# Sixteen attention heads and a ternary feed-forward: separate instruction orders for even and odd heads

### What is the reference?

```python
q_hk = (hidden_q @ Wq.T).reshape(Bv, Sv, H, K)          # group A
q_big = jnp.einsum('bshk,hkq->bshq', q_hk, w_kc_q)      # groups B, 384 wide
q_big = _apply_rope(q_big, sin_q[...], cos_q[...])      # POOL, DVE, ACT
q_r = jnp.einsum('bshq,hqr->bhsr', q_big, W_qr)         # group C, 64 wide
k_r = jnp.einsum('bld,hdr->bhlr', kv_r, W_kr)           # groups K, two heads at once
scores = jnp.einsum('bhsr,bhlr->bhsl', q_r, k_r)        # score 0..7
attn = jax.nn.softmax(scores, axis=-1)                  # max, exp, high, low
ctx_c = jnp.einsum('bhsl,bld->bhsd', attn, kv_r)        # group V
ctx_lat = jnp.einsum('bhsd,hkd->bhsk', ctx_c, w_kc_kv)  # M and O, with Wo
x = x + ctx @ Wo.T
# feed-forward: weights rounded to -1, 0, 1 by their mean absolute value ("abs")
```

### Which lines change?

Even and odd heads get lists of their own on PE, ACT, DVE and SP. The lists of the first and last period change in places. No instruction is added or taken away; A and V products are cut into more parts, which issue the same matmuls and only allow other items between them. The core of the diff, for the middle heads:

```diff
-PE_ORDER = (
-    ("K", 1, 0), ("score", 0), ("K", 1, 1), part(0, 1, A0), ("score", 1), ("B", 0, 0, "next"), ("B", 0, 1, "next"),
-    ("B", 0, 2, "next"), part(0, 2, V1), ("score", 2), part(1, 2, V1), ("score", 3), ("O", 1, 0, "last"),
...
-    ("score", 7), ("O", 0, 0), part(0, 3, C1), part(1, 3, C1), ("O", 0, 1), ("O", 0, 2), ("O", 0, 3), part(2, 3, C1),
+EVEN_PE = (
+    ("K", 1, 0), ("score", 0), part(0, 4, A0), part(1, 4, A0), part(2, 4, A0), ("K", 1, 1), part(3, 4, A0),
+    ("score", 1), ("B", 0, 0, "next"), ("B", 0, 1, "next"), ("B", 0, 2, "next"), part(0, 8, V1), part(1, 8, V1),
+    part(2, 8, V1), part(3, 8, V1), part(4, 8, V1), part(5, 8, V1), ("score", 2), part(6, 8, V1), part(7, 8, V1),
...
+    part(7, 8, V0), ("score", 6), ("score", 7), ("O", 0, 0), ("O", 0, 1), ("O", 0, 2), ("O", 0, 3), part(0, 3, C1),
+    part(1, 3, C1), part(2, 3, C1),
+ODD_PE = (
...
+    ("O", 1, 1, "last"), ("O", 1, 2, "last"), part(0, 4, A1), part(1, 4, A1), ("O", 1, 3, "last"), part(2, 4, A1),
...
+    ("K", 0, 0, "next"), part(4, 8, V0), ("K", 0, 1, "next"), part(5, 8, V0), ("B", 1, 2, "next"), part(6, 8, V0),
...
-ACT_ORDER = (
-    ("high", 7, "last"), ("K", 1, 0), A0, ("K", 1, 1), ("exp", 0), ("high", 0), ("exp", 1), ("high", 1),
-    ("B", 0, 2, "next"), V1, ("exp", 2), ("high", 2), ("double", 1, "last"), ("exp", 3), ("high", 3), A1, ("M",),
-    ("exp", 4), ("high", 4), ("abs", 2), ("abs", 0), C0, ("exp", 5), ("high", 5), ("K", 0, 0, "next"),
-    ("K", 0, 1, "next"), ("B", 1, 2, "next"), ("double", 0, "next"), V0, ("abs", 1), ("exp", 6), ("high", 6),
+EVEN_ACT = (
...
+    ("B", 0, 2, "next"), V1, ("exp", 2), ("high", 2), ("exp", 3), ("double", 1, "last"), ("high", 3), A1, ("abs", 2),
+    ("M",), ("exp", 4), ("high", 4), C0, ("exp", 5), ("high", 5), ("B", 1, 2, "next"), ("double", 0, "next"), V0,
+    ("exp", 6), ("high", 6), ("exp", 7), C1,
+ODD_ACT = (
...
+    ("high", 2), ("exp", 3), ("high", 3), ("double", 1, "last"), A1, ("M",), ("abs", 0), ("exp", 4), C0, ("high", 4),
+    ("exp", 5), ("high", 5), ("K", 0, 0, "next"), ("K", 0, 1, "next"), ("B", 1, 2, "next"), V0, ("double", 0, "next"),
+    ("exp", 6), ("high", 6), ("abs", 1), ("exp", 7), C1,
-DVE_ORDER = (
-    ("low", 7, "last"), ("K", 1, 0), ("max", 0), A0, ("K", 1, 1), ("max", 1), ("low", 0), ("B", 0, 0, "next"),
...
-    ("K", 0, 1, "next"), ("B", 1, 2, "next"), V0, ("max", 6), ("O", 0, 0), ("max", 7), ("O", 0, 1), ("low", 6),
+EVEN_DVE = (
+    ("low", 7, "last"), ("K", 1, 0), A0, ("max", 0), ("K", 1, 1), ("max", 1), ("low", 0), ("B", 0, 0, "next"),
...
+    ("max", 6), ("O", 0, 0), ("max", 7), ("low", 6), ("O", 0, 1), ("O", 0, 2), ("O", 0, 3), C1,
+ODD_DVE = (
+    ("low", 7, "last"), ("max", 0), A0, ("max", 1), ("low", 0), ("B", 0, 0, "next"), ("B", 0, 1, "next"), ("low", 1),
...
-SP_ORDER = (
-    ("pair",), ("turn", 7, "last"), ("lot", WRK), ("turn", 0), ("lot", WVO), ("chunk", 0), ("turn", 1), ("turn", 2),
-    ("turn", 3), ("lot", WQ), ("turn", 4), ("chunk", 1), ("turn", 5), ("turn", 6), ("lot", WC),
+EVEN_SP = (
+    ("turn", 7, "last"), ("lot", 2), ("lot", 3), ("chunk", 0), ("turn", 0), ("turn", 1), ("turn", 2), ("turn", 3),
+    ("turn", 4), ("turn", 5), ("lot", 0), ("turn", 6), ("lot", 1),
+ODD_SP = (
+    ("turn", 7, "last"), ("lot", 2), ("pair",), ("turn", 0), ("lot", 3), ("chunk", 0), ("turn", 1), ("turn", 2),
+    ("turn", 3), ("turn", 4), ("chunk", 1), ("lot", 0), ("turn", 5), ("lot", 1), ("turn", 6),
```

And in the last two periods (the first period's lists have `low 6` and the C1 group moved in the same way as `EVEN_DVE` and `EVEN_PE`):

```diff
 LATE_SP = (
...
-    ("turn", 3), ("raw", 0, 1), ("raw", 1, 0), ("raw", 1, 1), ("raw", 2, 0), ("raw", 2, 1), ("raw", 3, 0),
-    ("turn", 4), ("turn", 5), ("turn", 6), ("raw", 3, 1),
+    ("turn", 3), ("raw", 0, 1), ("raw", 1, 0), ("raw", 1, 1), ("raw", 2, 0), ("turn", 4), ("raw", 2, 1),
+    ("raw", 3, 0), ("turn", 5), ("raw", 3, 1), ("turn", 6),
 LAST_DVE = (
-    ("low", 7, "last"), ("max", 0), ("sum",), ("max", 1), ("G",), ("low", 0), ("low", 1), ("max", 2), V1, ("low", 2),
-    ("O", 1, 0, "last"), ("max", 3), ("max", 4), ("O", 1, 2, "last"), ("O", 1, 3, "last"), ("low", 3), ("low", 4),
+    ("max", 0), ("low", 7, "last"), ("sum",), ("max", 1), ("G",), ("low", 0), ("low", 1), ("max", 2), V1, ("low", 2),
+    ("max", 3), ("O", 1, 0, "last"), ("max", 4), ("O", 1, 2, "last"), ("low", 3), ("O", 1, 3, "last"),
...
```

More of the change, by code:

```diff
@@ L78 @@
 SIN_BY_POOL = ((0, 2), (1, 2))
-PE_ORDER = (
-    ("K", 1, 0), ("score", 0), ("K", 1, 1), part(0, 1, A0), ("score", 1), ("B", 0, 0, "next"), ("B", 0, 1, "next"),
-    ("B", 0, 2, "next"), part(0, 2, V1), ("score", 2), part(1, 2, V1), ("score", 3), ("O", 1, 0, "last"),
[L82 to L85, removed]
-    ("score", 7), ("O", 0, 0), part(0, 3, C1), part(1, 3, C1), ("O", 0, 1), ("O", 0, 2), ("O", 0, 3), part(2, 3, C1),
-)
@@ L88 @@
-ACT_ORDER = (
+EVEN_PE = (
+    ("K", 1, 0), ("score", 0), part(0, 4, A0), part(1, 4, A0), part(2, 4, A0), ("K", 1, 1), part(3, 4, A0),
+    ("score", 1), ("B", 0, 0, "next"), ("B", 0, 1, "next"), ("B", 0, 2, "next"), part(0, 8, V1), part(1, 8, V1),
+    part(2, 8, V1), part(3, 8, V1), part(4, 8, V1), part(5, 8, V1), ("score", 2), part(6, 8, V1), part(7, 8, V1),
+    ("score", 3), ("O", 1, 0, "last"), ("O", 1, 1, "last"), ("O", 1, 2, "last"), ("O", 1, 3, "last"), part(0, 4, A1),
+    part(1, 4, A1), part(2, 4, A1), part(3, 4, A1), ("score", 4), ("M",), part(0, 3, C0), part(1, 3, C0),
+    ("B", 1, 0, "next"), part(2, 3, C0), ("B", 1, 1, "next"), ("score", 5), part(0, 8, V0), part(1, 8, V0),
+    part(2, 8, V0), part(3, 8, V0), part(4, 8, V0), ("B", 1, 2, "next"), part(5, 8, V0), part(6, 8, V0),
+    part(7, 8, V0), ("score", 6), ("score", 7), ("O", 0, 0), ("O", 0, 1), ("O", 0, 2), ("O", 0, 3), part(0, 3, C1),
+    part(1, 3, C1), part(2, 3, C1),
+)
@@ new lines @@
+ODD_PE = (
+    ("score", 0), part(0, 4, A0), part(1, 4, A0), part(2, 4, A0), part(3, 4, A0), ("score", 1), ("B", 0, 0, "next"),
+    ("B", 0, 1, "next"), ("B", 0, 2, "next"), part(0, 8, V1), part(1, 8, V1), part(2, 8, V1), part(3, 8, V1),
+    ("score", 2), part(4, 8, V1), part(5, 8, V1), part(6, 8, V1), part(7, 8, V1), ("score", 3), ("O", 1, 0, "last"),
+    ("O", 1, 1, "last"), ("O", 1, 2, "last"), part(0, 4, A1), part(1, 4, A1), ("O", 1, 3, "last"), part(2, 4, A1),
+    part(3, 4, A1), ("score", 4), ("M",), part(0, 3, C0), part(1, 3, C0), ("B", 1, 0, "next"), part(2, 3, C0),
+    ("B", 1, 1, "next"), ("score", 5), part(0, 8, V0), part(1, 8, V0), part(2, 8, V0), part(3, 8, V0),
+    ("K", 0, 0, "next"), part(4, 8, V0), ("K", 0, 1, "next"), part(5, 8, V0), ("B", 1, 2, "next"), part(6, 8, V0),
+    part(7, 8, V0), ("score", 6), ("score", 7), ("O", 0, 0), part(0, 3, C1), part(1, 3, C1), ("O", 0, 1), ("O", 0, 2),
+    ("O", 0, 3), part(2, 3, C1),
+)
@@ L89 @@
+EVEN_ACT = (
     ("high", 7, "last"), ("K", 1, 0), A0, ("K", 1, 1), ("exp", 0), ("high", 0), ("exp", 1), ("high", 1),
-    ("B", 0, 2, "next"), V1, ("exp", 2), ("high", 2), ("double", 1, "last"), ("exp", 3), ("high", 3), A1, ("M",),
-    ("exp", 4), ("high", 4), ("abs", 2), ("abs", 0), C0, ("exp", 5), ("high", 5), ("K", 0, 0, "next"),
-    ("K", 0, 1, "next"), ("B", 1, 2, "next"), ("double", 0, "next"), V0, ("abs", 1), ("exp", 6), ("high", 6),
-    ("exp", 7), C1,
-)
-DVE_ORDER = (
-    ("low", 7, "last"), ("K", 1, 0), ("max", 0), A0, ("K", 1, 1), ("max", 1), ("low", 0), ("B", 0, 0, "next"),
-    ("B", 0, 1, "next"), ("low", 1), ("B", 0, 2, "next"), ("max", 2), V1, ("max", 3), ("O", 1, 0, "last"), ("low", 2),
-    ("O", 1, 1, "last"), ("O", 1, 2, "last"), ("O", 1, 3, "last"), ("low", 3), A1, ("max", 4), ("M",),
-    ("B", 1, 0, "next"), ("B", 1, 1, "next"), ("max", 5), C0, ("low", 4), ("low", 5), ("K", 0, 0, "next"),
-    ("K", 0, 1, "next"), ("B", 1, 2, "next"), V0, ("max", 6), ("O", 0, 0), ("max", 7), ("O", 0, 1), ("low", 6),
-    ("O", 0, 2), ("O", 0, 3), C1,
+    ("B", 0, 2, "next"), V1, ("exp", 2), ("high", 2), ("exp", 3), ("double", 1, "last"), ("high", 3), A1, ("abs", 2),
+    ("M",), ("exp", 4), ("high", 4), C0, ("exp", 5), ("high", 5), ("B", 1, 2, "next"), ("double", 0, "next"), V0,
+    ("exp", 6), ("high", 6), ("exp", 7), C1,
+)
@@ new lines @@
+ODD_ACT = (
+    ("high", 7, "last"), A0, ("exp", 0), ("high", 0), ("exp", 1), ("high", 1), ("B", 0, 2, "next"), V1, ("exp", 2),
+    ("high", 2), ("exp", 3), ("high", 3), ("double", 1, "last"), A1, ("M",), ("abs", 0), ("exp", 4), C0, ("high", 4),
+    ("exp", 5), ("high", 5), ("K", 0, 0, "next"), ("K", 0, 1, "next"), ("B", 1, 2, "next"), V0, ("double", 0, "next"),
+    ("exp", 6), ("high", 6), ("abs", 1), ("exp", 7), C1,
+)
+EVEN_DVE = (
+    ("low", 7, "last"), ("K", 1, 0), A0, ("max", 0), ("K", 1, 1), ("max", 1), ("low", 0), ("B", 0, 0, "next"),
+    ("B", 0, 1, "next"), ("low", 1), ("max", 2), ("B", 0, 2, "next"), V1, ("max", 3), ("O", 1, 0, "last"),
+    ("O", 1, 1, "last"), ("low", 2), ("O", 1, 2, "last"), ("O", 1, 3, "last"), ("low", 3), A1, ("max", 4), ("M",),
+    ("B", 1, 0, "next"), ("B", 1, 1, "next"), ("max", 5), C0, ("low", 4), ("low", 5), ("B", 1, 2, "next"), V0,
```

(79 more changed lines are left out.)

### Where does the old version spend its time?

How to read it: one execution, slowest core, us unless ns; L and a number is a source line. 1 busy time by engine, 2 the same in 40 slices (tenths; PEclk the granted TensorE clock), 3 DMA queues, 4 the chain that set the end, 5 groups by cost and what they waited for, 6 DMA issues and landing times.

```text
span 876.3 us, 12585 instructions
## 1 busy us (share of the span) xinstructions
PE 759.3 (87%) x3268; PEld 485.8 (55%) x3268; DVE 766.7 (87%) x1026; ACT 575.0 (66%) x838; POOL 576.8 (66%) x581
## 2 busy tenths in 40 slices
PE   3678898989899989898989899899989776769996
PEld 3556565656566656666666656565666433424543
DVE  5899899989998999899989998999899856798895
ACT  2477677767775867586767676777677675784332
POOL 5759674867486657665776677666857574876562
PEclk9989999999999999999999999999999888999999
DMA  9227766666658566757685757676768999500000
GB/s 331 73 44 145 156 132 134 125 154 132 150 115 169 111 148 123 163 116 163 120 163 121 157 116 156 129 150 127 147 135 181 249 230 230 217 0 25 13 24 36
DMA packets 294405, 118.50 MB, mean 135 GB/s; under 512 B 271856, under 2 KB 278000, under 8 KB 294128
## 3 DMA queue, kind: packets, MB, share of 16 engines
q1 hardware_dynamic: 293568, 116.68, 59.9%
q10 hardware_dynamic: 816, 1.57, 0.5%
HBM read 49.02 MB, written 2.10 MB: 58 GB/s over the span
## 4 chain that ended last, share of the span: by engine, by line
PE 44%; DVE 20%; issue 10%; ACT 10%; DMA 9%; SPq 4%; POOL 2%; DVEq 0%; ACTq 0%; POOLq 0%
PE banks L1396 30%; PE scores L1697 5%; PE scores L1484 4%; DMA raw_chunk<-in_val_w 4%; DMA pt<-rows 4%; DVE neg_max L1300 3%; DVE rows L1307 3%; PE banks L1712 3%; SPq L918 2%; DVE cv_lo L1265 2%; ACT scores L1162 2%; ACT cv_hi L1136 2%; DVE acc L1295 2%; DVE rest L1247 1%; ACT rows L1173 1%
## 5 line engine op out<-in xcount | busy, mean ns | idle before, releaser
L1307 DVE SCALAR_TENSOR_TENSOR rows<-scores,rows 128x1024 f16<-128x1024 f32 x128 | 154.8, 1220 | 18.5 <-ACT rows L1173 17.4
L1396 PE MATMUL banks<-pt,v_hi 128*128 128x512 f16 x512 | 156.5, 388 | 9.8 <-DMA pt<-rows 9.6
L1162 ACT ACTIVATE scores<-scores,neg_max 128x1024 f32<-128x1024 f32 x128 | 139.1, 1087 | 39.0 <-DVE neg_max L1300 38.5
L1300 DVE TENSOR_REDUCE neg_max<-scores 128x1 f32<-128x1024 f32 x128 | 155.7, 1217 | 4.2 <-PE scores L1484 3.7
L1032 POOL TENSOR_TENSOR rot_cos<-rot_cos,rot_sin 128x512 f32<-128x512 f32 x93 | 119.3, 1283 | 49.5 <-DVE rot_sin L1274 45.3
L1173 ACT ACTIVATE rows<-scores 128x1024 f16<-128x1024 f32 x128 | 131.0, 1024 | 5.9
L1040 POOL TENSOR_TENSOR rot_lo<-rot_cos,rot_hi 128x512 fp32r<-128x512 f32 x93 | 119.4, 1284 | 7.8
L1136 ACT CAST cv_hi<-banks 128x512 fp32r<-128x512 f32 x64 | 37.4, 585 | 106.8 <-PE banks L1396 106.2
L1396 PE MATMUL banks<-pt,v_lo 128*128 128x512 f16 x256 | 98.4, 384 | 0.0
L1295 DVE SCALAR_TENSOR_TENSOR acc<-banks,inv,acc 128x512 f32<-128x512 f32 x128 | 91.4, 745 | 6.4 <-PE banks L1396 2.5
L1396 PEld LDWEIGHTS banks<-pt,v_hi 128*128 128x128 f16 x512 | 45.4, 100 | 76.8 <-issue 34.5
(11 more groups left out here) (211 smaller groups left out, 1821.8 us busy)
## 6 DMA issues: line engine op xcount, KB each, us to landing
load<-in_pack SPq DMA_DIRECT2D x15, 320.0 KB, 3.8
raw_chunk<-in_out_w SPq DMA_DIRECT2D x8, 512.0 KB, 4.5
raw_chunk<-in_gate_w SPq DMA_DIRECT2D x8, 512.0 KB, 4.5
raw_chunk<-in_val_w SPq DMA_DIRECT2D x8, 512.0 KB, 4.8
raw<-in_gate_w SPq DMA_DIRECT2D x8, 512.0 KB, 5.4
raw<-in_val_w SPq DMA_DIRECT2D x8, 512.0 KB, 5.4
raw<-in_out_w SPq DMA_DIRECT2D x8, 512.0 KB, 7.1
load<-in_pack SPq DMA_DIRECT2D x15, 256.0 KB, 2.7
```

What stands on the lines that cost most here:

```text
L1162: nc.scalar.activation(scores[:, u % 2, :], scores[:, u % 2, :], ACT.Exp, bias=neg_max[:, u:u + 1], accum_out=sums[:, u:u + 1]).then_inc(e ...
L1300: nc.vector.tensor_reduce(neg_max[:, u:u + 1], scores[:, u % 2, :], AX, ALU.max, negate=True).then_inc(max_ready, 1)
L1307: nc.vector.scalar_tensor_tensor(out=rows[:, u % ROWS, 1, :], in0=scores[:, u % 2, :], scalar=WEIGHT_LIFT, in1=rows[:, u % ROWS, 0, :], op ...
L1396: mm = nc.tensor.matmul(out, ws[a], xs[c], start=first and n == 0, stop=last and n == 2)
```

### How fast was the old version?

| | |
|---|---|
| time, median of 3 | 876.99 us |
| profiled execution, its own time / its span | 878.43 us / 876.3 us |
| PE busy | 759.3 us (87%) |
| DVE busy | 766.7 us (87%) |
| ACT busy | 575.0 us (66%) |
| POOL busy | 576.8 us (66%) |
| chain that ended last | PE 44%, DVE 20%, issue 10%, ACT 10%, DMA 9% |

### What was predicted before the run?

TensorE and VectorE were taken as nearly full in the loop of heads, so only their waits could be won. Terms of -5.5, +2.5, -3 and -1.5 us summed to -7.5 us: 869.5 us, range 860 to 879.

### Faster or slower?

Run time went down by 1.6%.

The changed kernel takes 862.85 us (median of four runs, 861.9 to 864.44) against 876.6 us: 13.75 us less. The ratio is 0.9838 with a 95% interval from 0.9814 to 0.9862.

The account below looks back on a forecast made before the run.

Parts of the forecast that it names:

- The chunk wait goes, and TensorE feels it only through later waits; -3 us: Odd heads: ScalarE's 15.9 us of second-chunk waits should go; TensorE gains only via rows and value-split waits, -3 us.
- The wait for the weight split stays, since nothing moves in its path: Before the first B group, TensorE's 8.8 us wait for a GpSimd weight split stays; path over GpSimd and shared load buffer unchanged.
- A0 ahead of max 0 gives -5.5 us and the later exp 0 takes back 2.5 us: Seven even heads: earlier query split saves 0.8 us each, -5.5 us; later exp 0 costs 0.4 us each, +2.5 us.
- Gain of 1.5 us at the change to the last head: TensorE waits up to 6.3 us for a transpose there; turn 7 speeds up, max 0 precedes low 7; net -1.5 us.
- The slower rival: VectorE idles for TensorE's later A0, each even head loses about 0.9 us: 883 us; chance of slower by over 0.3%: 0.17.

### Why the prediction missed

869.5 us was forecast with a range of 860 to 879 us; 862.85 us was measured. The direction, the place (waits of TensorE in the middle heads, in front of the first B group) and most of the mechanisms named were there. The gain was 13.75 us where 7.1 us had been forecast (7.5 us off the 876.99 us then known), because the term for ScalarE's waits for the chunks was put at 3 us, and what that part of the change does measured 8 to 11 us.

**Main cause of the outcome.** The cause is the new place of the abs items on ScalarE and the new order of the sync queue. M is the product by which heads are compared here: times are from the start of ScalarE's copy of M in one head to that in the next, and the middle heads are those between the copies in heads 1 and 14. Exp 6 and low 6 are the exponential and the low half of softmax row tile 6, abs 1 is the sum over a loaded weight chunk, and cv_lo is the low part of the split query. In odd heads of the kernel before, ScalarE's exp 6 stood behind abs 1 and its wait of 2.3 us for a chunk. VectorE's low 6 waits for exp 6 (1.06 us in the head shown below), and VectorE then runs without a pause to the split of A0 (cv_lo), which TensorE's first B group of the next, even head needs. With only the abs items and the queue order changed that group started 1.0 us earlier after M (26.12 us for 27.13 us). The queue order moves the load of the weight `wc` ahead of turn 6, a transpose that waits for low 6, and is worth 0.3 us in each odd head. In the middle heads of the traces the two together are worth 8.0 us when they alone are put back in the changed kernel (11.1 us by the medians: 873.97 against 862.85 us) and 10.1 us when they are added to the kernel with the A0 move.

The A0 move (A0 ahead of max 0 on VectorE in even heads) is worth 1.2 us in the middle heads alone and 1.4 us with the rest (2.3 and 3.6 us by the medians, 874.27 and 866.46 us). A kernel with these two parts and none of the other moves took 862.83 us.

Done alone, the abs and queue moves gave only 1.9 us (874.72 us). The reason is the clock: in six of seven even heads the granted clock fell behind the pause of 1.84 us in front of the first B group, 1.56 us each by the one even head without a fall, 9.4 us in all. With the A0 move beside them that pause is 0.6 us and no fall came. So the 9.5 us by which the two parts together exceed the sum of both alone are nearly all clock. A further 1.7 us of the 13.9 us is one fall that the trace of the kernel before has and the changed one has not. That no fall came in the changed kernel was in no term of the prediction; to that extent the size of the gain is luck.

**"The chunk wait goes, and TensorE feels it only through later waits; -3 us": mis-sized.** This is the step that failed. With the abs items and the queue order put back in the changed kernel it took 873.97 us, 11.1 us more, 8.0 us of it in the middle heads. The estimate was bounded by TensorE's waits for rows (4.5 us) and for the value splits in front of the outputs (6.7 us). The first did go whole, from 4.5 us to nothing. The second did not: it grew to 8.8 us. But the delay also went through VectorE, and there it moved the end of cv_lo, so that TensorE's first B group came 1.0 us earlier in each even head while its own wait hardly changed (1.76 us before, 1.84 us with the abs and queue moves alone). And the wait for `wc`, which the prediction took as fixed, moved in odd heads (below). VectorE in an even head of the kernel before, from its last idle time to the split of A0:

```profile
390.91 1.23 DVE L1307 SCALAR_TENSOR_TENSOR rows<-scores,rows 128x1024 f16<-128x1024 f32 x1 [1.06 <-ACT rows L1173]
392.05 1.40 DVE L1295 SCALAR_TENSOR_TENSOR acc<-banks,inv,acc 128x512 f32<-128x512 f32 x2
393.48 0.68 DVE L1247 TENSOR_TENSOR rest<-banks,qr_hi 64x512 f32<-64x512 f32 x1
...
394.93 1.23 DVE L1307 SCALAR_TENSOR_TENSOR rows<-scores,rows 128x1024 f16<-128x1024 f32 x1
396.18 0.68 DVE L1253 TENSOR_TENSOR kr_even<-banks,kr_even 64x512 fp32r<-64x512 f32 x1
396.88 0.69 DVE L1254 TENSOR_TENSOR kr_odd<-banks,kr_odd 64x512 fp32r<-64x512 f32 x1
397.60 1.23 DVE L1300 TENSOR_REDUCE neg_max<-scores 128x1 f32<-128x1024 f32 x1
398.86 0.69 DVE L1265 TENSOR_TENSOR cv_lo<-banks,cv_hi 128x512 fp32r<-128x512 f32 x1
```

It waits 1.06 us for ScalarE's rows of tile 6 and then has no pause until cv_lo, which TensorE waits for: a delay ahead of low 6 arrives at cv_lo whole, and with it at the first B group. The same stretch of the changed kernel:

```profile
381.32 1.21 DVE L1330 SCALAR_TENSOR_TENSOR rows<-scores,rows 128x1024 f16<-128x1024 f32 x1
...
384.15 0.68 DVE L1270 TENSOR_TENSOR rest<-banks,qr_hi 64x512 f32<-64x512 f32 x1 [0.31 <-ACT qr_hi L1159]
...
388.36 0.69 DVE L1288 TENSOR_TENSOR cv_lo<-banks,cv_hi 128x512 fp32r<-128x512 f32 x1
```

From the start of low 6 to the start of cv_lo it is 7.95 us before and 7.04 us after, as max 0 (1.23 us) has left the row and a wait of 0.31 us has come in; the 1.06 us of waiting ahead of low 6 are gone. The Trainium skill ("PSUM — Partial Sum Buffer", section "Engine vs sequencer instructions") says that the queues of ScalarE and VectorE are strict FIFO. By that rule a wait in front of abs 1 is paid by exp 6 behind it, and the traces agree: exp 6 started 16.3 us after M behind the chunk and 14.4 us after M ahead of it.

**"The wait for the weight split stays, since nothing moves in its path": wrong.** TensorE's waits for wc_lo fell from 8.8 to 5.5 us. The path went over the sync queue, behind turn 6 in odd heads, and so over low 6 and exp 6. In odd heads the load came 2.4 us earlier after M (19.8 us for 22.2 us), and GpSimd's waits for it fell from 60.0 to 40.2 us, while those for the load of `wr` rose from 35.7 to 48.7 us. With the queue order alone put back the load was issued 20.7 us after M and the kernel took 865.23 us, 2.4 us more; the trace has 1.8 us of it in the middle heads, all in stretches that end in an odd head.

**"A0 ahead of max 0 gives -5.5 us and the later exp 0 takes back 2.5 us": both halves too small, the second the more.** (Seven times the 0.8 and 0.4 us of the prediction are 5.6 and 2.8 us.) TensorE's wait for cv_lo at the first B group fell from 1.74 to 0.50 us per even head, more than the 0.8 us forecast. But most of it came back later in the same head: 0.64 us as waits for a transpose in front of V1 and 0.31 us in front of the outputs, where 0.4 us had been put. With this part put back, the stretches that end in an even head were 0.26 us longer each; in the kernel before, doing it alone made them 0.2 us shorter. The net is 1.2 to 1.4 us in the middle heads where 3 us were forecast. By the medians it is 3.6 us (866.46 us), but the trace of that kernel has lost as much before head 1, where nothing differs, by its clock.

**"Gain of 1.5 us at the change to the last head": did not come.** From the M of head 14 to the end it is 203.8 us before and 203.9 us after. The 6.3 us that the prediction took for this place stood elsewhere, in front of the last head's own V1 at 740.67 us, and became 8.3 us. At the change of heads TensorE waited 1.2 us for the transpose in the kernel before and 1.7 us in the changed one.

**Not in the prediction: the clock.** In the kernel before the granted clock fell once in seven even heads (0.67 in the 4 us from the first B group on), after a pause of 1.77 us, and that stretch took 46.16 us where its neighbours took 44.4 us. In the changed kernel it did not fall in any. The timed executions show the same: of 22 of the kernel before, the fastest (872.22 us) had a mean granted clock of 0.978 and the three slowest (880.18 to 880.59 us) 0.963 to 0.965.

**The slower rival**, that VectorE would sit idle for A0 in every even head, did not come true: in the stretch shown above cv_lo starts without a wait for its input.

### What carries over to other kernels?

When several engines hand work to a nearly full one, price a stall on a side engine by following it: if every engine on the way to the bound one runs without a pause behind it, the whole stall arrives there, even where the wait named at that point keeps its length. A wait that goes away at one point is worth only what does not come back as waits further on: 1.24 us less in front of one group was worth 0.2 to 0.26 us here. And when a part that should pay gives nothing alone, look at the granted clock around the pause it leaves: two parts worth 2.3 and 1.9 us alone were worth 13.7 us together, and 9.4 us of that were clock falls behind the pause that the second part left. Last, in an in-order queue put whatever waits for a slow transfer behind the work on the chain, and loads that feed the bound engine ahead of items that wait for late results.

### What did the runs show of the hardware?

That the granted clock can fall behind a pause of under 2 us, in a TensorE that was otherwise nearly always busy, was not expected. The pause in front of the first B group and the granted clock of the 4 us from its end, for the seven even heads:

| kernel | pauses, us | heads with a fall |
|---|---|---|
| before | 1.73 to 1.77 | 1 (0.67) |
| abs and queue moves alone | 1.83 to 1.90 | 6 (0.58 to 0.64) |
| changed, A0 behind max 0 again | 1.68 to 1.77 | 0 |
| changed | 0.50 to 0.51 | 0 |
| changed, queue order undone | 0.83 to 1.93 | 0 |
| A0 ahead of max 0 alone | 1.18 to 2.40 | 0 |

The length of the pause alone doesn't settle it: pauses of 1.93 and 2.40 us had no fall behind them. Nor do the lists: at a place in the first 44 us where all nine kernels do the same, behind a pause of 1.79 to 1.95 us, the clock fell in three traces (0.57 to 0.63) and stayed at 1.00 in six. What the engine does around the pause was not tried. While the lower level lasts, the same 128x512 matmuls start every 0.42 to 0.43 us and not every 0.23 us, and one such fall costs this kernel about 1.6 us. The Trainium skill ("TensorE: Matmul & The Clock Gate", section "What's actually happening") names two states of this clock gate, 1.2 and 2.4 GHz, and none between. The traces agree, since values like 0.63 are means over 4 us with about 3 us at the lower level.

Left open: why the kernel with the small moves (those of V1, C1, O 1 3 and low 6) and A0 behind max 0 keeps its clock in all seven even heads after pauses of 1.7 us, where the one without the small moves loses it in six of seven after 1.8 us. With both main parts in place these moves made no difference in the medians, 862.85 against 862.83 us.
